# Values' bias added while the attention outputs are split, in place of products of the bias with the output weights

## What was changed

ScalarE's copy of the turned outputs becomes an addition of the bias column, and VectorE's subtraction becomes an addition and a subtraction in one instruction. The 24 products with one column, the split of the bias and the operation that added the output's bias are gone; `add_wo` now adds `bo` alone.

```diff
+        def v_bias(x):
+            col = 2 * PAIRS + x % PAIRS
+            return b_col[:, col:col + 1]
...
-                act.activation(oT_hi[:, x % 2, :], ps_m[:, 0, :], ACT.Copy).then_inc(S["oTh_ok"], 1)
+                act.activation(oT_hi[:, x % 2, :], ps_m[:, 0, :], ACT.Identity, bias=v_bias(x)).then_inc(S["oTh_ok"], 1)
...
-            act.activation(bv_hi[:, :], b_col[:, 2 * PAIRS:3 * PAIRS], ACT.Copy).then_inc(S["bv_ok"], 1)
...
-                nc.vector.tensor_tensor(oT_lo[:, x % 2, :], ps_m[:, 0, :], oT_hi[:, x % 2, :], ALU.subtract).then_inc(S["oTl_ok"], 1)
-
-
-            def output_bias():
-                dve.wait_ge(S["b_turned"], 1)
-                nc.vector.tensor_tensor(b_out[:, :], ps_m[:, 1, 0:1], b_col[:, 3 * PAIRS:3 * PAIRS + 1], ALU.add).then_inc(S["b_out_ok"], 1)
+                nc.vector.scalar_tensor_tensor(out=oT_lo[:, x % 2, :], in0=ps_m[:, 0, :], scalar=v_bias(x), in1=oT_hi[:, x % 2, :],
+                                               op0=ALU.add, op1=ALU.subtract).then_inc(S["oTl_ok"], 1)
...
-                    dve.wait_ge(S["b_out_ok"], 1)
-                    nc.vector.scalar_tensor_tensor(out=dst, in0=ps_m[:, 0, :], scalar=b_out[:, :], in1=dst,
+                    nc.vector.scalar_tensor_tensor(out=dst, in0=ps_m[:, 0, :], scalar=b_col[:, 3 * PAIRS:3 * PAIRS + 1], in1=dst,
                                                    op0=ALU.add, op1=ALU.add).then_inc(S["acc_ok"], 1)
...
-                dve.wait_ge(S["bv_ok"], 1)
-                nc.vector.tensor_tensor(bv_lo[:, :], b_col[:, 2 * PAIRS:3 * PAIRS], bv_hi[:, :], ALU.subtract).then_inc(S["bv_ok"], 1)
...
-            def weigh_bias():
-                pe.wait_ge(S["bv_ok"], 2)
-                for j in range(PAIRS):
-                    c, d = AT[("o", j)], ps_m[:, 1, 0:1]
-                    wait_weights(c)
-                    ins = three(d, w_hi[:, c, :], w_lo[:, c, :], bv_hi[:, j:j + 1], bv_lo[:, j:j + 1],
-                                start=j == 0, stop=j == PAIRS - 1)
-                ins.then_inc(S["b_turned"], 1)
...
-                        if x == BIAS_PAIR + 1:
-                            pe.wait_ge(S["b_out_ok"], 1)
...
-                    if at == place["prep"] and x == BIAS_PAIR:
-                        pe.wait_ge(S["vlo_ok"], NB + x + 1)
-                        weigh_bias()
```

More of the change, by code:

```diff
@@ L32 @@
               gates1=3, gates2=4, gates3=10, gates4=11, x1=0, stats0=1, stats1=2, stats2=6, ln=0,
-              ln_lo=0, diff=0, bias=0, small=10, gate_lo=2)
+              ln_lo=0, diff=0, small=10, gate_lo=2)
 PE_FIRST = dict(proj_k=8, proj_q=9, proj_v=None)
@@ L84, in preln_layer @@
     POOL_GROUPS = tuple(range(2, len(groups)))
-    BIAS_PAIR = 4
     BIAS_WITH = 5
@@ L109, in preln_layer @@
         b_col = sb("b_col", [P, 3 * PAIRS + 1], F32)
-        bv_hi = sb("bv_hi", [P, PAIRS], BF16)
-        bv_lo = sb("bv_lo", [P, PAIRS], BF16)
-        b_out = sb("b_out", [P, 1], F32)
         y_tok = sb("y_tok", [P, B, NB, D], F32)
@@ L156, in preln_layer @@
         ps_m = pb("ps_m", [P, 2, N])
-        names = """ident selz gate_zero w_hi_ok w_lo_ok w_lo_pool warm_ok b_in rw_in rw_ok bv_ok b_turned b_out_ok
+        names = """ident selz gate_zero w_hi_ok w_lo_ok w_lo_pool warm_ok b_in rw_in rw_ok
             pinit var_ok ln_chain root_ok rstd_ok shift_ok xn_first xn_dve xn_ok xT xT_hi_ok xT_lo_ok x1T_in
@@ L685, in _ @@
                         o_lo(x - 1)
-                    if x == BIAS_PAIR - 1 and at == place["small"]:
+                    if x == 3 and at == place["small"]:
                         small_lows()
-                    if x == BIAS_PAIR + 1 and at == place["bias"]:
-                        output_bias()
                     if x == PAIRS + 2 and at == place["x1"]:
```

## The computation

```python
x = x + attn(layernorm(x))          # x: 16 x 512 x 128
x = x + ffn(layernorm(x))           # 2 shared experts, 16 routed, top 4

def attn(y):
    q, k, v = y @ Wq.T + bq, y @ Wk.T + bk, y @ Wv.T + bv     # 16 heads of 64
    att = softmax(q @ k.T / 8)
    out = att @ v                    # heads side by side: 512 x 1024
    return out @ Wo.T + bo           # 512 x 128
```

## Where the time went without the edit

| | |
|---|---|
| median of three runs | 230.35 us |
| the profiled execution's own time | 230.43 us |
| span in its profile, slowest core | 228.6 us |
| granted TensorE clock of the eight cores | 0.997 to 1.000 |
| TensorE (PE) busy | 217.2 us, 95% of the span |
| VectorE (DVE) busy | 183.2 us, 80% |
| GpSimd (POOL) busy | 174.8 us, 76% |
| ScalarE (ACT) busy | 138.5 us, 61% |
| chain that ended last | PE 67%, DVE 21%, issue 6%, ACT 4% |
| TensorE's waits from 72 to 195 us | 2.6 us: for `kt` 0.7, for exponentials 0.6, for `q_lo` 0.6, for `o_sb` 0.4, for maxima 0.2 |

### Profiler output for the unedited kernel

How to read it: one execution, slowest core, us unless ns; L and a number is a source line. 1 busy time by engine, 2 the same in 40 slices (tenths; PEclk the granted TensorE clock), 3 DMA queues, 4 the chain that set the end, 5 groups by cost and what they waited for, 6 DMA issues and landing times.

```text
span 228.6 us, 6434 instructions; the slowest of 8 cores (227.9 to 228.6 us)
## 1 busy us (share of the span) xinstructions
PE 217.2 (95%) x2660; PEld 121.6 (53%) x2660; DVE 183.2 (80%) x302; ACT 138.5 (61%) x249; POOL 174.8 (76%) x175
## 2 busy tenths in 40 slices
PE   7899899999999999999999899999998999999993
PEld 2323556555665665555656555566565557444430
DVE  3488899997998798888979998888898726597464
ACT  2597776659674777575747555866464457539430
POOL 1099799998887898889899987777778863475551
PEclk9999999999999999999999999999999999999999
DMA  6992000000000000000000000000000000000011
GB/s 131 257 296 80 0 3 6 0 4 0 3 3 0 3 3 0 3 4 0 3 0 3 3 1 3 3 0 3 1 3 3 0 3 3 0 0 4 1 46 46
DMA packets 4109, 5.28 MB, mean 23 GB/s; under 512 B 624, under 2 KB 2288, under 8 KB 4080
## 3 DMA queue, kind: packets, MB, share of 16 engines
q1 hardware_dynamic: 3808, 4.74, 7.3%
q10 hardware_dynamic: 272, 0.13, 0.2%
HBM read 4.35 MB, written 0.52 MB: 21 GB/s over the span
## 4 chain that ended last, share of the span: by engine, by line
PE 67%; DVE 21%; issue 6%; ACT 4%; POOL 1%; POOLq 0%; DVEq 0%; ACTq 0%
PE ps_s L869 15%; DVE mx L586 6%; PE ps_o L861 5%; PE ps_o L862 5%; PE ps_o L863 5%; PE ps_z L835 4%; PE ps_m L795 4%; PE ps_m L799 3%; PE ps_m L796 3%; PE ps_o L951 3%; PE ps_s L877 3%; DVE o_sb L597 3%; PE ps_m L903 3%; ACT p L435 2%; DVE q_lo L574 2%
## 5 line engine op out<-in xcount | busy, mean ns | idle before, releaser
L316 POOL TENSOR_TENSOR p_lo<-p 128x512 bf16<-128x512 f32 x126 | 133.1, 1081 | 23.3 <-ACT p L435 23.2
L435 ACT ACTIVATE p<-ps_s 128x512 f32<-128x512 f32 x128 | 69.7, 596 | 55.0 <-PE ps_s L869 29.5
L586 DVE TENSOR_REDUCE mx<-ps_z 128x2 bf16<-128x1024 f32 x60 | 73.3, 1221 | 7.4 <-PE ps_z L835 7.0
L861 PE MATMUL ps_o<-vt,p 128*128 128x65 bf16 x512 | 56.2, 193 | 0.6 <-DVE o_sb L597 0.4
L861 PEld LDWEIGHTS ps_o<-vt,p 128*128 128x128 bf16 x512 | 47.6, 97 | 16.2 <-issue 4.8
L862 PE MATMUL ps_o<-vt,p 128*128 128x64 bf16 x512 | 56.2, 195 | 0.0
L863 PE MATMUL ps_o<-vt,p_lo 128*128 128x65 bf16 x512 | 55.8, 192 | 0.0
L862 PEld LDWEIGHTS ps_o<-vt,p 128*128 128x128 bf16 x512 | 47.7, 97 | 5.7
L863 PEld LDWEIGHTS ps_o<-vt,p_lo 128*128 128x128 bf16 x512 | 47.8, 99 | 0.0
L869 PE MATMUL ps_s<-q_hi,kt 64*128 64x512 bf16 x128 | 25.0, 387 | 2.4 <-ACT p L435 1.8
L869 PE MATMUL ps_s<-q_hi,k_lo 64*128 64x512 bf16 x128 | 24.3, 376 | 0.0
(11 more groups left out here) (171 smaller groups left out, 377.8 us busy)
## 6 DMA issues: line engine op xcount, KB each, us to landing
w<-w SPq DMA_DIRECT2D x12, 256.0 KB, 7.9
x1T<-yT SPq DMA_DIRECT2D x1, 512.0 KB, 8.3
outT<-o_st SPq DMA_DIRECT2D x4, 128.0 KB, 1.8
y_tok<-y SPq DMA_DIRECT2D x1, 256.0 KB, 9.4
y_tok<-y ACTq DMA_DIRECT2D x1, 128.0 KB, 2.8
y_tok<-y SPq DMA_DIRECT2D x1, 128.0 KB, 3.4
w<-w SPq DMA_DIRECT2D x1, 128.0 KB, 7.0
b_col<-b_cols SPq DMA_DIRECT2D x1, 12.5 KB, 5.7
```

The lines of the kernel that those rows point to most:

```text
L316: nc.gpsimd.tensor_tensor(p_lo[:, h, kc, :], p32[:, h, kc, :], p_hi(h, kc), ALU.subtract).then_inc(S["plo_ok"], 1)
L435: act.activation(p32[:, h, kc, :], ps_s[:, s % 2, :], ACT.Exp, scale=SCALE).then_inc(S["exp_ok"], 1)
L586: nc.vector.tensor_reduce(mx[:, x % 2, :, t], max_banks(x, t)[:, :, :], AX.X, ALU.max).then_inc(S["max_ok"], 1)
L861: mm(d, ph, vh, start=(kc == 0 and t == 0), stop=False, skip_group_check=True)
```

## On the chip

The edit hardly moved the run time (-0.3%).

The changed kernel takes 229.60 us in the median of 8 runs (228.98 to 229.78), the kernel before 230.31 us in the 8 runs that go with them (229.77 to 230.47). The ratio is 0.997, with a 95% interval of 0.9958 to 0.9982: 0.7 us less, where 0.4 us less were predicted.

A forecast was written before the change was run, and what follows sets the result against it. TensorE, busy for 95% of the span, was taken to bound the kernel where the change acts. The sum was 230.35 - 0.67 (products) + 0.15 (last pair) + 0.10 (loop) = 229.93 us, range 229.2 to 230.7 us.

The forecast's parts named there:

- a gain of over 0.2%: Whole kernel: faster by over 0.2%, chance 0.43, against 0.37 for within 0.2% and 0.20 for slower by over 0.2%.
- the products: End of the fifth pair: 24 one-column products leave TensorE's row, from 71.77 us to the next scores at 72.44, saving 0.67 us.
- the longer splits: 16 splits each on ScalarE and VectorE: 93 ns and 57 ns more, 0.15 us per pair.
- The way to the other side: Loop: 15 pairs each pass on 0.08 us, 1.2 us, plus the last pair's 0.15: 231.0 us; slower by over 0.2%, chance 0.20.
- the small operations that go with the change: ScalarE's 0.20 us before the first exponential and VectorE's two of about 0.15 us end no wait; counted as nothing.
- TensorE sets the pace: Attention loop, 72 to 195 us: TensorE waits only some 2.6 us, so removed work is worth nearly its own length.
- 0.10 us on the loop: Whole loop: both splitting engines mostly have slack, but TensorE's short waits may grow; 0.1 us added.
- 0.15 us on the last pair: Before the last output product: both halves of the split lie on the chain that ended last, so 0.15 us count in full.

## Looking back

### Why the prediction was right, and which step of it was not

The forecast was 229.9 us, 0.2% less, in a range of 229.2 to 230.7 us, with a gain of over 0.2% as the likeliest case. Measured were 229.6 us and a ratio of 0.997 (0.9958 to 0.9982). The direction holds. That the sum behind it came within 0.3 us is in part luck: a gain of 0.42 us was missed, and 0.22 us of opposite errors, 0.09 us too much for the products and 0.13 us too little for the longer splits, hid half of it. The way to the other side that it priced, 231.0 us, lay outside its own range.

**The main cause of the gain is two things.** The 24 one-column products are off TensorE's row, 0.58 us in the traces: with them and the one addition that used their sum left out of the old kernel it took 229.62 us against 230.25 us. And a subtraction of 16 columns on VectorE, `rw_lo` (the low part of the routing weights), no longer waits for GpSimd: 0.17 us in place of 1.16 us, which brings TensorE 0.42 us forward by step 4 of the loop. With only the small `bv_lo` (the low part of the values' bias) ahead of it left out, all 24 products still there, the old kernel took 229.96 us, 0.3 us less; with only `bv_lo` and its high part put back, the new kernel took 230.03 us and lost 0.4 of its 0.7 us.

**The step that failed: the small operations that go with the change end no wait, so they were counted as nothing.** That is true of their own 0.15 to 0.20 us, and wrong of what they do to their neighbours. `bv_lo` delayed the next operation, `rw_lo`, by 0.07 us, and that put it on the other side of a race with GpSimd's subtraction of `w_lo` in which, without `bv_lo`, it is 0.01 to 0.04 us ahead. In the groups of VectorE `rw_lo` had a row of its own, 1.16 us for 128x16, some twenty lines below those that I read. Beside `bv_lo`'s 0.16 us for half the columns, that row asked for a reason.

**TensorE sets the pace, so its work is worth its length: right, 0.58 us where 0.67 were put down.** The 0.67 us were the distance from the start of the first one-column product (71.77 us) to the next scores (72.44 us). Before, the scores began 0.70 us behind the last product with the values, and after the change 0.12 us. The sum should have compared two hand-overs to the scores, with and without products, and not taken the whole distance.

**The longer splits: right for the loop and the last pair, one pair short.** I put 0.10 us on the loop and 0.15 us on the last pair, 0.25 us together. With plain splits in the changed kernel it took 229.21 us in place of 229.60 us, so they cost 0.4 us. Up to step 5 of the 16 the trace shows none of it; 0.09 us come up to step 14. The rest falls on the last two pairs: 0.13 us on the last but one, pair 14, and 0.16 us on the last. Pair 14 was the term left out. In the last step no projections lie between its split and its output products, first before and then after:

```profile
190.77 0.69 DVE L607 TENSOR_TENSOR oT_lo<-ps_m,oT_hi 128x512 bf16<-128x512 f32 x1 [0.27 <-ACT oT_hi L372]
191.51 0.19 PE L863 MATMUL ps_o<-vt,p_lo 128*128 128x65 bf16 x1
191.54 0.38 PE L795 MATMUL ps_m<-oT_hi,w_hi 128*128 128x512 bf16 x1
```

```profile
189.78 0.75 DVE L606 SCALAR_TENSOR_TENSOR oT_lo<-ps_m,b_col,oT_hi 128x512 bf16<-128x512 f32 x1 [0.36 <-ACT oT_hi L372]
190.42 0.19 PE L853 MATMUL ps_o<-vt,p_lo 128*128 128x65 bf16 x1
190.58 0.39 PE L785 MATMUL ps_m<-oT_hi,w_hi 128*128 128x512 bf16 x1
```

Before, the low part ended at 191.46 us, and the output products began 0.03 us behind the product ahead of them, without a wait. After, they begin 0.16 us behind it, 0.05 us behind the low part's end at 190.53 us: 0.13 us of waiting. The pair before that one was split in time: its low part ended 0.30 us ahead of its output products, and it passed nothing on.

**The way to the other side, in which each of 15 pairs passes on 0.08 us: no.** The loop up to step 14 lost 0.09 us in all. Most of VectorE's 63 ns were taken up where it waits for GpSimd anyway: the next subtraction with two inputs in SBUF, `k_lo`, shrank from 1073 to 1025 ns in the mean.

Put right, the sum is 230.31 - 0.58 (products) - 0.42 (`rw_lo`) + 0.09 (loop) + 0.13 (pair 14) + 0.16 (last pair) = 229.69 us, against 229.60 us measured.

### What to carry to other kernels

A small operation whose duration is out of all proportion to its size (1.16 us for 16 columns) is waiting inside its record, and the table of waits doesn't show it; look at what GpSimd was doing at that moment, and put VectorE's subtractions of two SBUF tiles where GpSimd is idle, or a short one just ahead of GpSimd's instruction. When a change takes an operation out, look at what follows it in the same queue, not only at who waited for it. And near the end of a loop, where the filling work runs out, price added latency for each of the last steps by the room between its split and the products that need it, not for the last alone: here the third last pair had 0.30 us of room and passed nothing on, and the last two passed on 0.13 and 0.16 us.

### What the runs showed of the hardware that was not expected

- The same 128x512 split costs 690 ns with a bias column and 598 ns without on ScalarE, and 747 ns against 684 ns on VectorE.
